# The first tile's x added by DVE behind the projection, and two of w_fc2's eight tiles split by DVE

**Profiler page.** One profiled execution on the slowest core, in us unless ns is written; L12 is line 12 of the kernel. 1 busy time (PEld: TensorE's weight loads), 2 busy tenths in 40 slices (PEclk: granted clock), 3 DMA queues, 4 the chain that ended last, 5 costly groups with the idle time before them and its releaser, 6 DMA issues.

```text
span 82.1 us, 1564 instructions; the slowest of 8 cores (80.2 to 82.1 us)
## 1 busy us (share of the span) xinstructions
PE 71.3 (87%) x518; PEld 52.1 (64%) x518; DVE 50.2 (61%) x107; ACT 49.4 (60%) x96; POOL 50.8 (62%) x102
## 2 busy tenths in 40 slices
PE   2995869999999889999988898999899479999960
PEld 2994866628877656635445445453589179999950
DVE  0448779469597997586959983010459982464240
ACT  6072886985926499439818664986918240998000
POOL 5988993595450029999999999999999500000000
PEclk9999999999999999999999999999999985899999
DMA  0659999999998412121000000000000000000012
GB/s 16 175 121 240 291 315 312 319 280 285 359 342 260 139 54 100 70 81 41 8 0 4 0 0 8 0 0 0 0 0 0 0 8 0 0 0 0 0 57 71
DMA packets 5543, 8.12 MB, mean 99 GB/s; under 512 B 800, under 2 KB 4256, under 8 KB 5536
## 3 DMA queue, kind: packets, MB, share of 16 engines
q1 hardware_dynamic: 5536, 8.03, 32.5%
HBM read 6.59 MB, written 0.26 MB: 83 GB/s over the span
## 4 chain that ended last, share of the span: by engine, by line
PE 59%; DVE 13%; DMA 10%; ACT 7%; SPq 4%; issue 3%; ACTq 0%
DMA wqk<-in_w_qk 10%; PE MX L615 7%; PE O L550 6%; PE ST L532 6%; PE W L443 4%; PE MX L461 4%; PE ST L433 3%; DVE nm L848 3%; PE ST L604 3%; PE MX L604 3%; ACT PB L722 3%; PE W L369 2%; PE W L604 2%; PE W L516 2%; PE O L433 2%
## 5 line engine op out<-in xcount | busy, mean ns | idle before, releaser
L848 DVE TENSOR_REDUCE nm<-MX 128x2 f32<-128x1024 f32 x16 | 18.9, 1219 | 2.6 <-PE MX L461 2.5
L532 PE MATMUL ST<-QP,KP 64*128 64x256 f32 x52 | 7.9, 324 | 1.4 <-DVE QP L854 0.6
L990 POOL TENSOR_TENSOR w_low<-FULL,UH 128x256 fp32r<-128x256 f32 x5 | 3.5, 732 | 8.5 <-ACT FULL L683 8.5
L722 ACT ACTIVATE PB<-ST 128x512 f32<-128x512 f32 x14 | 7.6, 602 | 1.7 <-PE ST L532 1.5
L722 ACT ACTIVATE FULL<-ST 128x512 f32<-128x512 f32 x12 | 6.5, 595 | 3.3 <-PE ST L532 3.2
L532 PEld LDWEIGHTS ST<-QP,KP 64*128 64x128 f32 x52 | 5.1, 185 | 5.4 <-issue 2.9
L375 PE MATMUL W<-ident 128*128 128x128 f32 x34 | 6.1, 356 | 1.6 <-POOL ident L937 1.6
L375 PEld LDWEIGHTS W<-ident 128*128 128x128 f32 x34 | 5.8, 269 | 1.6 <-POOL ident L937 1.6
L461 PE MATMUL MX<-KP,QP 64*128 64x512 f32 x32 | 6.3, 427 | 0.1
L916 DVE TENSOR_TENSOR UH<-U,UH 128x256 fp32r<-128x256 f32 x8 | 3.4, 425 | 4.8 <-ACT U L751 4.8
L615 PE MATMUL MX<-w_high,UH 128*128 128x256 f32 x32 | 6.2, 282 | 0.0
(11 more groups left out here) (204 smaller groups left out, 182.2 us busy)
## 6 DMA issues: line engine op xcount, KB each, us to landing
wada<-in_w_ada SPq DMA_DIRECT2D x1, 1024.0 KB, 11.6
w<-in_w_fc SPq DMA_DIRECT2D x2, 512.0 KB, 14.8
w<-in_w_fc SPq DMA_DIRECT2D x1, 1024.0 KB, 18.6
RW<-in_rows SPq DMA_DIRECT2D x1, 896.0 KB, 14.3
X<-in_x SPq DMA_DIRECT2D x4, 128.0 KB, 3.0
wada<-in_w_ada SPq DMA_DIRECT2D x2, 256.0 KB, 5.4
wqk<-in_w_qk SPq DMA_DIRECT2D x1, 512.0 KB, 8.0
KP<-UH SPq DMA_DIRECT2D x8, 64.0 KB, 3.7
```

Source lines behind the costliest of these rows:

```text
L532: mm = pe.matmul(bank, k_rows(g, e, pair, HALF_ROWS)[:, kt * P:(kt + 1) * P], q_rows(g, e, pair, HALF_ROWS), start=True, stop=True)
L722: act.activation(probabilities(s)[:, PAIRS * e:PAIRS * (e + 1), :].rearrange("p j n -> p (j n)"), score_bank(u)[:, :], ACT.Exp).then_inc(e ...
L848: dve.tensor_reduce(nm[:, g % 2, t, pair:GH:PAIRS], both, AX.X, ALU.max, negate=True).then_inc(maxed, 1)
```

**Old kernel.**

| what | value |
|---|---|
| time, median of 3 runs | 83.65 us (83.47 to 83.88) |
| the profiled execution: time, span of its slowest core | 83.82 us, 82.1 us |
| spans of cores 0 to 7 | 80.4, 82.0, 82.1, 80.2, 81.7, 80.4, 81.6, 80.4 us |
| mean granted TensorE clock, same order | 1.0, 0.979, 0.979, 1.0, 0.979, 1.0, 0.979, 1.0 |
| busy share PE, DVE, ACT, POOL | 87%, 61%, 60%, 62% |
| chain that ended last, by engine | PE 59%, DVE 13%, DMA 10%, ACT 7%, SPq 4% |
| POOL on w_fc2: first start, last end (core 2) | 49.05 us, 64.73 us |
| TensorE idle before the second norm's transposes, and before fc1 (core 2) | 0.60 us, 0.94 us |

**Reference program.**

```
sh1, sc1, g1, sh2, sc2, g2 = split(silu(c) @ w_ada + b_ada, 6)
h = layernorm(x) * (1 + sc1) + sh1
x = x + gamma1 * g1 * attention(h)          # softmax attention, projection w_proj + b_proj
h = layernorm(x) * (1 + sc2) + sh2
x = x + gamma2 * g2 * (gelu(h @ w_fc1 + b_fc1) @ w_fc2 + b_fc2)
```

**Change tried.** The first tile's base product is dropped: the projection starts its PSUM bank afresh, and DVE adds x + bias to it into `XB[:, 0, :]`, from which the statistics, the normalised tile and the later bias are then taken. The second tile keeps its product. Tiles 6 and 7 of w_fc2 are split by DVE, one after the third `max_turn`, one after the third `o_norm`; POOL keeps six. Before the second norm's transposes four identity products run instead of five, and two more run behind the transposes. POOL's subtractions of the first weights are counted unit by unit, with w_v ahead of the last unit.

```diff
--- before.py
+++ after.py
@@ -96,7 +96,7 @@
             order.append(("a_turn", 0))
         maxima(MAXIMA_BY[min(s, len(MAXIMA_BY) - 1)])
 
-    order += [("values", STEPS - 2), ("base", 0), ("values", STEPS - 1), ("o_copy", G - 1), ("base", 1),
+    order += [("values", STEPS - 2), ("values", STEPS - 1), ("o_copy", G - 1), ("base", 1),
               ("o_turn", G - 1), ("o_norm", G - 1), ("proj", 0), ("proj", 1), ("a_turn", 1), ("last_proj",), ("ada",)]
     return order
 
@@ -116,7 +116,10 @@
 
 LATE_STEP = 10
 
-WARM_INPUTS, WARM_NORM1, WARM_NORM2 = 16, 1, 5
+WARM_INPUTS, WARM_NORM1, WARM_NORM2 = 16, 1, 4
+WARM_TURNED = 2
+
+W2_BY_POOL = 6
 
 SAME = 64
 
@@ -249,7 +252,7 @@
         rows_in_place = {2: sem("rows_of_group_2"), G - 1: sem("rows_of_last_group")}
         gate_done, gate_raw = sem("gate_done"), sem("gate_raw")
         weighted1, biased = sem("weighted1"), sem("biased")
-        w1_split, w2_split = sem("w1_split"), sem("w2_split")
+        w1_split, w2_split, w2_rest_split = sem("w1_split"), sem("w2_split"), sem("w2_rest_split")
         weights_high, weights_low = [sem("w_qk_high"), sem("w_v_high")], sem("weights_low")
         tokens_high, tokens_low = sem("tokens_high"), sem("tokens_low")
         max_done, maxed, max_split = sem("max_done"), sem("maxed"), sem("max_split")
@@ -362,7 +365,7 @@
 
             def projection(k, t):
                 return pe.matmul(MX[t][:, 0:C], AT[:, k, t * P:(t + 1) * P], wpg[:, k, :],
-                                 start=False, stop=(k == KT - 1))
+                                 start=(t == 0 and k == 0), stop=(k == KT - 1))
 
             def products(bank, left, right):
                 for k in range(KT):
@@ -437,7 +440,7 @@
                             pe.wait_ge(tokens_high, KT)
                             pe.wait_ge(tokens_low, KT)
                             pe.wait_ge(weights_high[0], 1)
-                            pe.wait_ge(weights_low, 1)
+                            pe.wait_ge(weights_low, {K_MID: 1, Q_MID: 2, KQ_LAST: 4}[u])
                         for part in range(3):
                             w, h = by_halves(part)
                             mm = pe.matmul(bank, wh[w][:, k, cols], HTH[:, h, k, 0:n],
@@ -478,7 +481,7 @@
                 if stage == "v":
                     t = a[0]
                     pe.wait_ge(weights_high[1], 1)
-                    pe.wait_ge(weights_low, 2)
+                    pe.wait_ge(weights_low, 3)
                     if t < 2:
                         pe.wait_ge(full_ready[2 + t], 1)
                         pe.wait_ge(high_ready[2 + t], 1)
@@ -575,6 +578,7 @@
 
                     pe.wait_ge(weighted1, 1)
                     pe.wait_ge(a_ready, 1)
+                    pe.wait_ge(maxed, G * QT * PAIRS)
                     projection(0, a[0])
                 if stage == "a_turn":
                     k = a[0]
@@ -593,6 +597,7 @@
                 for k in range(KT):
                     pe.transpose(TURN2_BANKS[t][k][:, 0:P], NRM[:, t, k * P:(k + 1) * P],
                                  ident[:, :]).then_inc(turned2, 1)
+            keep_warm(WARM_TURNED, MX[3])
             pe.wait_ge(affine, 2)
             pe.wait_ge(w1_split, 1)
             pe.wait_ge(h2_high, KT * QT)
@@ -629,6 +634,7 @@
             for m in range(first_tiles):
                 hidden(m, False).then_inc(fc1_done, 1)
             pe.wait_ge(w2_split, 1)
+            pe.wait_ge(w2_rest_split, FT - W2_BY_POOL)
             pe.wait_ge(x1_biased, QT)
             for m in range(first_tiles, FT):
                 if m >= len(FC1_BANKS):
@@ -761,6 +767,16 @@
                 ins.then_inc(dve_step, 1)
                 dve.wait_ge(dve_step, steps[0])
 
+            def split_w2(m):
+                dve.wait_ge(w2_in, 16)
+                dve.wait_ge(bias2_ready, 1)
+                link(dve.tensor_tensor(w2[:, m, :], w2[:, m, :], gate2[:, :], ALU.mult))
+                dve.wait_ge(rows_in_place[2], 16 * 12)
+                dve.wait_ge(rows_in_place[G - 1], 16 * 12)
+                link(dve.tensor_copy(w2_high[:, m, :], w2[:, m, :]))
+                dve.tensor_tensor(w2_low[:, m, :], w2[:, m, :], w2_high[:, m, :].bitcast(F32),
+                                  ALU.subtract).then_inc(w2_rest_split, 1)
+
             def add_shift(m, columns):
                 return dve.tensor_tensor(rest[:, m, 1, :], rest[:, m, 1, :], columns, ALU.add)
 
@@ -852,6 +868,8 @@
                     dve.wait_ge(max_turned, g + 1)
                     both = QP[:, PAIRS * g:PAIRS * (g + 1), :].rearrange("p s n -> p (s n)")
                     dve.tensor_tensor(both, both.bitcast(F32), MAX_TURN_BANKS[g][:, :], ALU.add).then_inc(max_copied, 1)
+                    if g == G - 1:
+                        split_w2(W2_BY_POOL)
                 if stage == "max_split":
                     g = a[0]
                     dve.wait_ge(maxed, QT * PAIRS * (g + 1))
@@ -873,6 +891,8 @@
                         over = rden[:, t, :].rearrange("p (i e) -> p i e", e=2).unsqueeze(3)
                         dve.tensor_tensor(normed_heads(g, t), sums_t, over.broadcast_to([P, PAIRS, 2, D]),
                                           ALU.mult).then_inc(o_normed, 1)
+                    if g == G - 2:
+                        split_w2(FT - 1)
                 if stage == "a_turn" and a[0] == KT - 1:
                     k = a[0]
                     dve.wait_ge(a_turned, QT * k + 1)
@@ -880,16 +900,19 @@
                                       ALU.mult, ALU.add).then_inc(a_last_ready, 1)
 
 
-            for t in range(QT):
+            dve.wait_ge(projected, 1)
+            dve.wait_ge(biased, 1)
+            link(dve.tensor_tensor(XB[:, 0, :], MX[0][:, 0:C], XB[:, 0, :], ALU.add))
+            for t, x1 in enumerate((XB[:, 0, :], MX[1][:, 0:C])):
                 dve.wait_ge(projected, t + 1)
-                link(dve.bn_stats(st6[:, t, :], MX[t][:, 0:C]))
+                link(dve.bn_stats(st6[:, t, :], x1))
                 ins = dve.bn_aggr(mv[:, t, :], st6[:, t, :])
             ins.then_inc(stats_ready, 1)
 
             scales(QT, 2)
             dve.wait_ge(turned, KT * TT)
-            for t in range(QT):
-                dve.tensor_scalar(NRM[:, t, :], MX[t][:, 0:C], mv[:, t, 0:1], rs[:, t:t + 1],
+            for t, x1 in enumerate((XB[:, 0, :], MX[1][:, 0:C])):
+                dve.tensor_scalar(NRM[:, t, :], x1, mv[:, t, 0:1], rs[:, t:t + 1],
                                   ALU.subtract, ALU.mult).then_inc(normed2, 1)
             dve.wait_ge(ada_done, 3)
             link(add_shift(1, ADA2_BANK[:, 0:KT * SAME:SAME]))
@@ -909,7 +932,8 @@
 
             dve.wait_ge(bias2_ready, 1)
             for t in range(QT):
-                dve.tensor_tensor(XB[:, t, :], MX[t][:, 0:C], gbias2[:, :], ALU.add).then_inc(x1_biased, 1)
+                x1 = MX[1][:, 0:C] if t else XB[:, 0, :]
+                dve.tensor_tensor(XB[:, t, :], x1, gbias2[:, :], ALU.add).then_inc(x1_biased, 1)
             for m in range(FT):
                 dve.wait_ge(gelu_high, m + 1)
                 dve.wait_ge(gelu_ready, m + 1)
@@ -975,12 +999,12 @@
                     ins.then_inc(place_ready, 1)
             pool.memset(KP[:, 2 * PAIRS:SLOTS, :].bitcast(F32), 1.0)
             pool.memset(QP[:, 2 * PAIRS:SLOTS, :].bitcast(F32), 0.0).then_inc(rows_blank, 1)
-            for i, (src, first, piece) in enumerate(((wqk[:, :, HALVED * P:UNITS * P], 0, P), (wv[:, :, :], QKV, C))):
+            for i, src, c0, first, n in ((0, wqk, K_MID * P, 0, P), (0, wqk, Q_MID * P, P, P), (1, wv, 0, QKV, C),
+                                         (0, wqk, KQ_LAST * P, 2 * P, P)):
                 pool.wait_ge(weights_high[i], 1)
-                for c in range(0, src.shape[-1], piece):
-                    for k in range(KT):
-                        ins = pool.tensor_tensor(wh[1][:, k, first + c:first + c + piece], src[:, k, c:c + piece],
-                                                 wh[0][:, k, first + c:first + c + piece].bitcast(F32), ALU.subtract)
+                for k in range(KT):
+                    ins = pool.tensor_tensor(wh[1][:, k, first:first + n], src[:, k, c0:c0 + n],
+                                             wh[0][:, k, first:first + n].bitcast(F32), ALU.subtract)
                 ins.then_inc(weights_low, 1)
             for u in range(K_MID, UNITS):
                 n = NQ if u in OWN_ONLY else N
@@ -1027,7 +1051,7 @@
             pool.tensor_tensor(gbias2[:, :], gate2[:, :], RW[:, ROW_B2, :], ALU.mult).then_inc(bias2_ready, 1)
             pool.wait_ge(rows_in_place[2], 16 * 12)
             pool.wait_ge(rows_in_place[G - 1], 16 * 12)
-            for m in range(FT):
+            for m in range(W2_BY_POOL):
                 link(pool.tensor_tensor(w2[:, m, :], w2[:, m, :], gate2[:, :], ALU.mult))
                 link(pool.tensor_copy(w2_high[:, m, :], w2[:, m, :]))
                 ins = pool.tensor_tensor(w2_low[:, m, :], w2[:, m, :], w2_high[:, m, :].bitcast(F32), ALU.subtract)
```

**Effect.** Run time went down by 2.9%.

| | before | after |
|---|---|---|
| time, median | 83.77 us (83.47 to 84.13, 4 runs) | 81.40 us (81.17 to 81.57, 4 runs) |
| profiled execution: time, span of its slowest core | 83.82 us, 82.1 us | 81.29 us, 79.5 us |
| spans of all cores | 80.2 to 82.1 us | 79.0 to 79.5 us |
| mean granted clock | 1.0 on four cores, 0.979 on four | 0.995 to 1.0 |
| projection ready to start of fc1 | 5.73 us (core 2) | 5.10 us (core 0) |

The ratio of the times is 0.9712, with a 95% interval of 0.9633 to 0.9791: faster by 2.4 us, with 81.6 us forecast.

A forecast was written before the change was run, and what follows sets the result against it. Bound: one chain from attention's last projection through DVE statistics and normalised tiles to TensorE's fc1 and fc2. Terms -0.05 + 0.45 - 0.95 - 0.15 - 0.1 = -0.8 gave 82.85 us, 81.3 if the clock holds; predicted 81.6, range 81.0 to 83.2.

The forecast's parts named there:

- the two reasons for the clock: Before fc1, the shorter DVE chain and two products behind the transposes fill about a third of TensorE's 0.6 and 0.94 us idle.
- sq and err lose 0.95 us: Second norm's small DVE operations: with POOL ending near 60.8 us, each falls from 0.65 to 0.17 us, 0.95 less together.
- The normalised tiles lose 0.15 us: Second norm, between statistics and fc1: the normalised tiles take perhaps 0.15 us less.
- The product with the identity is free: Ahead of the projection: the next product waits for ACT's last exponentials anyway, so dropping this 0.63 us product gains at most 0.05.
- The addition costs 0.45 us: After the projection, ahead of the first statistics: DVE adding x puts some 0.45 us on the chain, hand-over included.
- The release of the first weights gives 0.1 us: Kernel start: releasing the w_qk halves earlier gives 0.1 us.
- The clock holds on all cores, worth up to 1.6 us: From 66 to 67 us on: no core falls to half clock, given 55%, taking off up to 1.6 us, to 81.3.
- The strongest way to slower: DVE's tile split takes over 3.4 us against 2.67 idle and slows POOL; sq and err still collide: 84.3 us; slower 0.06.
- its own two cases: Whole kernel: 82.85 us from the summed terms, or 81.3 us if additionally no core's clock falls, given 55%.

**Why the prediction was right, and where a step of it was not.**

The forecast was 81.6 us; 81.40 us was measured. The direction and the mechanism were right; the sizes of three terms and one of the two reasons for the clock were not. The main cause of the outcome is that POOL now finishes its share of w_fc2 at 60.8 us instead of 64.7, ahead of DVE's small operations in the second norm. With all eight tiles given back to POOL and the rest of the change kept, the kernel took 83.83 us, 0.9973 (0.9933 to 1.0013) of the kernel before; with the split by DVE as the only part of the change, cores at full clock spanned 79.3 us at the median instead of 80.2, and none of 32 core spans shows the mean clock (0.979) of a fall in fc1 alone.

- **sq and err lose 0.95 us.** Right. Two operations on 128x2 elements took 0.64 and 0.65 us, each ending within about 0.01 us of a POOL operation; they take 0.16 each now, and with the split alone the stretch from the projection to fc1 went from 5.73 to 4.77 us. The Trainium skill's page "SBUF — State Buffer", section "Who interferes with whom", says that a DVE instruction with two inputs in SBUF contends with a GpSimd instruction that reads SBUF, and that the later one waits for the whole of the other. The traces agree: sq and err have two such inputs and waited, while the reciprocal, with one input, took 0.17 us inside a POOL operation of 0.74. They show it in the other direction too, with 0.92 us for a POOL operation of 0.73 that started beside DVE's split. Two inputs are not the only case, though: a tensor_scalar on 128x2 with one tensor input (ve) was held as well, at 0.72 us, when all tiles were POOL's.
- **The normalised tiles lose 0.15 us.** Wrong. With the split alone they took 0.99 us, as before. They read PSUM, and POOL had not held them up. This estimate had no row behind it. In the changed kernel the pair does take 0.12 us less (0.87), but by another cause: the first tile is read from SBUF. That the size is near 0.15 is luck.
- **The product with the identity is free.** Right. TensorE stood idle for 0.66 us in its place, waiting for ACT's exponentials, and with the product put back the stretch after the projection began no later.
- **The addition costs 0.45 us.** Right for the operation (0.43 and 0.02 of hand-over) but too large as a net cost. With the product put back, projection to fc1 took 4.77 instead of 5.09 us, so about 0.33: with the addition the first tile is normalised from SBUF in 0.41 us, and the pair is done 0.12 us sooner. This part of the change is a loss.
- **The release of the first weights gives 0.1 us.** Too small; this is the term of the sum that was mis-sized. Made alone, it took undisturbed cores from 80.3 to 79.9 us. On core 2, the slowest core and the one that the other terms were read on, the wait was about 0.1; six of the eight cores waited 0.28 to 0.51 us. With the sizes measured, the sum is +0.33 - 0.96 - 0.4 = -1.0 us in place of -0.8, and cores at full clock show it: 80.3 to 79.3.
- **The clock holds on all cores, worth up to 1.6 us.** Right as an outcome, given 55%, and wrong in one of its two reasons. Before, four of eight cores ran fc1 at 0.5 for about 3.3 us and spanned 81.6 to 82.1 us; after, none did, in 32 core spans of four runs. The idle time of TensorE, which was to fall by about a third, fell by more than half, from 0.60 and 0.94 us to 0.18 and 0.50. But the two products behind the transposes are not needed for the clock. With them taken away and the idle time ahead of fc1 back at 0.94 us, none of 40 core spans shows a fall. What every kernel that kept its clock has lost is the 0.60 us ahead of the transposes: it is 0.18 us or nothing there, by the shorter DVE chain. Where the split was given back to POOL, this wait was 0.75 or 1.46 us and the clock fell again on part of the cores, in the profiled execution on one of the six with 1.46. That it is this gap and not the sum of both (1.54 us before, 0.94 or less wherever the clock held on all cores) was not tested by itself.
- **The strongest way to slower: DVE's split of a tile takes over 3.4 us, overruns its gap and holds POOL up.** It did not. The first tile took 2.26 us of the 2.67 available. POOL was slowed by only a few tenths, and was done 1.3 us before sq.

So the 2.4 us of the slowest core are about 1.0 us of shorter chain and earlier start, and the rest is the clock: in 22 of 23 runs of the kernel before on one chip, the slowest core was one with a mean clock of 0.979 or less. The forecast of 81.6 us lies between its own two cases, 81.3 us if the clock holds and 82.85 if it does not; that it came within 0.2 us owes something to luck, as the first was given only 55% and the chain's part was 0.2 us too small.

That cores with the same idle times, 0.60 and 0.94 us, fall or don't fall within one execution fits what the Trainium skill's page "TensorE: Matmul & The Clock Gate", section "What's actually happening", says of the window in which TensorE's activity is watched: it is "free-running" and does not start anew with a kernel. No run here shows that window, and how much of either idle time may come back before a core falls was not measured.

**What to carry to other kernels.**

When a DVE operation on a handful of elements takes 0.6 us, look for the GpSimd operation that ends with it: work that is off the critical path can still stretch it, and it is enough to be finished before the short serial stage, here by moving a quarter of it into a gap of DVE. Price such a change twice, once for the chain and once for TensorE's clock, since here the cores whose clock fell behind waits of 0.60 and 0.94 us took about 1.5 us more. And read a wait on all cores before sizing it: the slowest core may be the one that hides it.

**What was unexpected of the hardware.**

- An operation of two elements per partition is held up as long as a large one. Beside POOL, ve, on 128x2 and with a single tensor input, took 0.72 us instead of 0.17, and the normalisation from SBUF 0.90 instead of 0.41; the same normalisation from PSUM was not delayed (0.53). On the cores where ve began 0.01 us ahead of the POOL operation, it kept its 0.17.
- With POOL doing all tiles, the same program lost 0.56 us on two cores and 1.26 to 1.28 us on the six others of one execution (5.66 and about 6.37 against 5.10 us), by the phase in which the two engines met.
- Whole dies, or pairs of cores, had a granted clock of 0.81 in a stretch between about 22 and 28 us, on the second chip also to 38 us, in kernels with and without the change. The Trainium skill's page "TensorE: Matmul & The Clock Gate", section "Seeing it yourself", names such a state, 13 of 16 clock pulses for a whole die. 13/16 is 0.8125, and the trace agrees in size. It does not agree in the whole die: on the second chip, with the split as the only part of the change, cores 4 and 5 had it and cores 6 and 7 of the same die stayed at 1.00.
